# Attention, routed experts and a ternary feed-forward on one core: silu as one ScalarE function in the shared experts, biases as one input row, a Gram matrix of two products, and new openings

### Which function is being tuned?

```python
xn = layernorm(x)
q, k, v = xn @ Wq.T + bq, xn @ Wk.T + bk, xn @ Wv.T + bv
s = ((sigmoid(norm(q) @ norm(k).T / 16 - log(2048)) @ v) @ Wo.T + bo) * layerscale
g = silu(routed_16_experts_top4(xn) + silu(xn @ G.T) * (xn @ U.T) @ Dn.T)
x = x + s * g
xn = layernorm(x)
sc = xn @ K.T                               # bank of 2048 keys
s = gelu(sc / |sc| * sqrt(2048)) @ V
g = silu(gelu(xn @ ternary(W1).T + b1) @ ternary(W2).T + b2)
x = x + s * g
```

### What does the change do?

- The shared experts' silu is one ScalarE function, `Silu`, in place of a sigmoid and a product on DVE; that product, its buffer and its semaphore go. ACT loads the table of `Silu` ahead of the first one, and of `Sigmoid` again behind the last stored rows.
- `biasz`, `bias3`, `ones_x` and the two bias matmuls of `project` go. The normalised rows sum to zero over their features, so feature 0's column may be taken off every other column of a weight (`take_first`), and the row of feature 0 in `xT` is set to ones (times `X_S`) by POOL (`bias_row`), with the biases in its weight row. For Wq and Wk that row is written from `bqk`; bv is put into column 0 of Wv ahead of the product with Wo.
- `gram_part` makes high by high (`gram_ps`) and high by low (`cross_ps`) alone. ACT copies the latter as fp16 (`cross_m`), and six small matmuls by an identity add it and its transpose.
- Opening: the third chunk of x is loaded ahead of the large weights, the fourth ahead of the shared ones; the addition of EPS goes to POOL; the statistics of the first four chunks are taken ahead of the first low part.
- First projection: DVE takes the statistics of tiles 0 and 1, and ACT the values' high halves, ahead of the last stored rows of the shared experts. POOL scatters nothing beside tiles 0 to 3, and 16 rows instead of 20 beside all; 28 instead of 27 tiles' rows are left for the attention.
- After the second attention: the last rows of s lie in `xr` and not where the norm of chunk 1 is written, so that this norm doesn't wait for their store; POOL's product for chunk 2 waits for the first chunk's low halves; chunk 1's first half is turned ahead of the feed-forward steps; DVE's waits for stores stand later.

```diff
-        bias_step = sem("bias_step")
+        less_first = sem("less_first")
+        ones_row = sem("ones_row")
@@
-                   [reg_e[:, lo:lo + 1024].rearrange("p (m d) -> p m d", d=D) for lo in (4608, 7168)]]
+                   [reg_e[:, 4608:5632].rearrange("p (m d) -> p m d", d=D), xr[:, :, :]]]
@@
             load(st_rw, a["L0_ffn_router_weight"], "rw")
+            load_x_all(2)
             load(st_wq, rows(a["L0_attn_Wq"]), "qk")
...
             load(st_wv, rows(a["L0_attn_Wv"]), "o_v")
-            load_x_all(2)
+            load(bvf[:, :], a["L0_attn_bv"].rearrange("(t p) -> p t", p=P), "vb", allow_slow_non_contiguous=True)
+            load_x_all(3)
@@
             def ln_rows(c, i, g, more):
+                pool.wait_ge(ln["mv"], at(c))
+                pool.wait_ge(ln["xn"], at(2 * (c - 2) + 1))
+                pool.tensor_scalar(ve[:, i, :], mv[:, i, :, 1], EPS, None, ALU.add).then_inc(ln["ve"], 1)
                 pool.wait_ge(ln["ve"], at(c))
@@
+            def bias_row(b):
+                pool.wait_ge(rt_mm, NCH)
+                pool.wait_ge(shx["gu"], at(SX // B * (b + 1) - 1))
+                for h in range(2):
+                    pool.memset(xT[h][0:1, 0, b * S:(b + 1) * S], 0.0 if h else X_S).then_inc(ones_row, 1)
+            by(pool, SX, 4, shared_lo, pauses={SX // B: lambda: bias_row(0)})
@@
-            beside = [0, 0] + [1 if t < 4 or t % 2 else 2 for t in range(2, S // P)]
+            beside = [0] * 4 + [2 - t % 2 if t < 12 else 1 for t in range(4, S // P)]
@@
+            pool.wait_ge(q4["l1"], at(1))
             gated(2)
@@
-                pe.matmul(s_bank[i % 4][:, :], ones_x[:, :], biasz[:, 0:2 * D], start=True, stop=False)
...
-                pe.matmul(v_ps, ones_x[:, :], biasz[:, 2 * D:3 * D], start=True, stop=False)
@@
-            gram_part([m for m in range(NB // P) if m % KN < 2], True, False)
+            for y, ps in ((1, cross_ps), (0, gram_ps)):
+                gram_part(ps, y, [m for m in range(NB // P) if m % KN < 2], True, False)
             pe.wait_ge(late_out, len(late))
             for b in range(2):
                 turn_x(0, b, s_bank[2 + b])
-            gram_part([m for m in range(NB // P) if m % KN >= 2], False, True).then_inc(gram_mm, 1)
+            others = [m for m in range(NB // P) if m % KN >= 2]
+            gram_part(cross_ps, 1, others, False, True).then_inc(gram_mm, 1)
+            gram_part(gram_ps, 0, others, False, False)
+            pe.wait_ge(gram_hi, 1)
+            for k in range(KC):
+                pe.matmul(gram_ps[:, k, :], ident_m[:, :], cross_m[:, k, :], start=False, stop=False,
+                          skip_group_check=True)
+                for n in range(KC):
+                    mm = pe.matmul(gram_ps[:, k, n * P:(n + 1) * P], cross_m[:, n, k * P:(k + 1) * P], ident_m[:, :],
+                                   start=False, stop=(k == KC - 1 and n == KC - 1), skip_group_check=True)
+            mm.then_inc(gram_mm, 1)
@@
-                    act.activation(sx_sg[:, e, :], s_bank[2 * e][:, :], ACT.Sigmoid, scale=1.0 / QK_PS
+                    act.activation(sx_sg[:, e, :], s_bank[2 * e][:, :], ACT.Silu, scale=1.0 / QK_PS
@@
+                act.wait_ge(shx["lo"], at(SX - 1))
+                for t in range(2):
+                    values_hi(0, t, t)
                 for h in range(2):
                     rows_out(NCH - 1, h)
+                act.activation(thr[:, 0:1], onesf[:, 0:1], ACT.Sigmoid)
@@
+            norm_x1(1)
             sigmoid_step(S // CW, 2)
+            act.activation(ident_m[:, :], ident[:, :], ACT.Copy, scale=MIX_S)
+            act.wait_ge(gram_mm, 1)
+            copy(cross_m[:, :, :], cross_ps, 1.0 / MIX_S, gram_hi)
             act.activation(thr[:, 0:1], onesf[:, 0:1], ACT.Gelu)
-            act.wait_ge(at_mix[1].stored[1], at_mix[1].st(S // CW // 2))
-            norm_x1(1)
@@
+            def take_first(w):
+                for t in range(KC):
+                    ins = dve.tensor_scalar(w[:, t, 1:D], w[:, t, 1:D], w[:, t, 0:1], None, ALU.subtract)
@@
             x_moments(0)
-            x_moments(1, lambda: shifts(0, 0, ln, 2))
-            shifts(1, 1, ln, 2)
-            x_moments(2)
+            for c in range(1, 3):
+                x_moments(c, lambda: shifts(c - 1, (c - 1) % 2, ln, 2))
+            dve.wait_ge(ld["qk"], 16 * 2)
+            for w in (st_wq, st_wk):
+                take_first(w).then_inc(less_first, 1)
+            x_moments(3)
@@
-                    dve.tensor_tensor(sx_t1[:, e, :], sx_sg[:, e, :], s_bank[2 * e][:, :], ALU.mult
-                                      ).then_inc(shx["t1"], 1)
-                    dve.scalar_tensor_tensor(out=sx_hh[:, e, :], in0=sx_t1[:, e, :], scalar=H_S / (QK_PS * QK_PS),
+                    dve.scalar_tensor_tensor(out=sx_hh[:, e, :], in0=sx_sg[:, e, :], scalar=H_S / QK_PS,
@@
-                gate(dve, before)
-                if b == 1:
+                if b == 0:
+                    dve.wait_ge(shx["lo"], at(SX - 1))
+                    dve.wait_ge(shx["dn"], at(2 * (NCH - 2) + 1))
+                else:
+                    gate(dve, before)
                     gate(dve, end_late)
@@
                 row_moments(0, 0)
                 row_moments(1, 1)
+                if b == 0:
+                    gate(dve, before)
```

148 lines of the change are left out of this document (66 added, 82 removed).

### Where does the old version spend its time?

One profiled execution on the slowest core, in us unless ns is written; L12 is line 12 of the kernel. 1 busy time (PEld: TensorE's weight loads), 2 busy tenths in 40 slices (PEclk: granted clock), 3 DMA queues, 4 the chain that ended last, 5 costly groups with the idle time before them and its releaser, 6 DMA issues.

```text
span 1256.6 us, 26657 instructions
## 1 busy us (share of the span) xinstructions
PE 1213.6 (97%) x8985; PEld 868.5 (69%) x8986; DVE 892.8 (71%) x1913; ACT 555.5 (44%) x1044; POOL 426.0 (34%) x391
## 2 busy tenths in 40 slices
PE   4899999999999999999999999999999999999998
PEld 3556667676688888866666667777766666666665
DVE  7897867565467766668899888999755455545554
ACT  6534643333266666656333334766632222222221
POOL 3332777776309180045777761231000000000000
PEclk9899999999999999999999999999999999999999
DMA  9898323333288666521566556442111011101100
GB/s 288 262 391 328 98 102 110 130 123 121 85 261 263 193 192 192 183 89 45 149 200 203 166 184 231 134 135 68 66 54 51 1 51 51 51 0 50 51 18 17
DMA packets 134063, 169.22 MB, mean 135 GB/s; under 512 B 12197, under 2 KB 121914, under 8 KB 131674
## 3 DMA queue, kind: packets, MB, share of 16 engines
q1 hardware_dynamic: 117386, 130.21, 31.7%
q0 software_dynamic: 12368, 33.70, 8.4%
q10 hardware_dynamic: 4224, 4.19, 1.0%
HBM read 84.18 MB, written 83.89 MB: 134 GB/s over the span
## 4 chain that ended last, share of the span: by engine, by line
PE 82%; DVE 7%; issue 5%; POOL 3%; ACT 2%; DMA 2%; SPq 0%; DVEq 0%; POOLq 0%; ACTq 0%
PE bank L1191 28%; PE sums L1238 24%; PE bank L1117 8%; PE sums L1205 5%; PE sums L1127 4%; PE bank L1097 3%; PE bank L1034 2%; PE sums L1366 2%; PE sums L1050 1%; POOL xg_d L821 1%; PE sums L1040 1%; DVE reg_e L2088 1%; PE sums L1069 1%; PE bank L1160 1%; PE bank L1059 1%
## 5 line engine op out<-in xcount | busy, mean ns | idle before, releaser
L2098 DVE TENSOR_SCALAR reg_w<-reg_w 128x512 f16<-128x512 f32 x320 | 146.8, 459 | 218.9 <-ACT reg_w L1590 218.5
L1238 PE MATMUL sums<-reg_v,reg_w 128*128 128x256 f16 x2304 | 282.4, 273 | 0.0
L1238 PEld LDWEIGHTS sums<-reg_v,reg_w 128*128 128x128 f16 x2304 | 225.4, 98 | 66.1
L1768 DVE SCALAR_TENSOR_TENSOR reg_w<-reg_w 128x512 f16<-128x512 f32 x320 | 223.1, 697 | 11.0
L1191 PE MATMUL bank<-reg_qk 128*128 128x512 f16 (+1 forms) x768 | 186.6, 379 | 0.0
L1191 PE MATMUL bank<-reg_qk,kbT 128*128 128x512 f16 (+1 forms) x768 | 186.6, 379 | 0.0
L1590 ACT ACTIVATE reg_w<-bank 128x512 f32<-128x512 f32 x128 | 76.5, 597 | 245.1 <-PE bank L1191 244.9
L1590 ACT ACTIVATE reg_w<-bank,nlogs 128x512 f32<-128x512 f32 x128 | 88.0, 688 | 179.2 <-PE bank L1191 172.8
L844 POOL DMA_INDIRECT reg_e<-yg_d,slot_i x128 | 131.0, 1023 | 46.5 <-issue 34.1
L839 POOL DMA_INDIRECT xg_d<-xr,icol x108 | 108.8, 1008 | 48.4 <-issue 26.4
L1191 PEld LDWEIGHTS bank<-reg_qk,kbT 128*128 128x128 f16 x768 | 75.1, 98 | 63.3
(11 more groups left out here) (242 smaller groups left out, 1739.8 us busy)
## 6 DMA issues: line engine op xcount, KB each, us to landing
xg_d<-kbT SPq DMA_DIRECT2D x18, 1024.0 KB, 5.5
xin<-xg_d SPq DMA_DIRECT2D x72, 256.0 KB, 2.8
yg_d<-xr SPq DMA_DIRECT2D x72, 256.0 KB, 2.2
reg_qk<-in_L_attn_x_dram SPq DMA_DIRECT2D x8, 512.0 KB, 8.2
sh_d<-xin SPq DMA_DIRECT2D x16, 256.0 KB, 3.2
xr<-xn_d SPq DMA_DIRECT2D x32, 128.0 KB, 2.1
reg_e<-sh_d SPq DMA_DIRECT2D x32, 128.0 KB, 2.7
moe_d<-reg_e SPq DMA_DIRECT2D x32, 128.0 KB, 2.0
```

The source lines that it names most:

```text
L1238: mm = pe.matmul(a_bank[2 * i + q // 2][:, (q % 2) * D:(q % 2 + 1) * D], part[:, j % 4, q * P:(q + 1) * P], m.second(y, j), start=(j == 0 ...
L1768: ins = dve.scalar_tensor_tensor(out=out_ap, in0=in_ap, scalar=scale, in1=hi_ap, op0=ALU.mult, op1=ALU.subtract)
L2098: dve.tensor_scalar(ah[:, j % 4, :], att[:, j % 2, :], m.split, None, ALU.mult).then_inc(m.hi_done, 1)
```

### How fast was the old version?

| | |
|---|---|
| median of three executions | 1259.47 us |
| the profiled execution's own time | 1259.82 us |
| its span, first to last instruction | 1256.6 us |
| PE busy | 1213.6 us, 97% of the span |
| DVE busy | 892.8 us, 71% |
| ACT busy | 555.5 us, 44% |
| POOL busy | 426.0 us, 34% |
| mean granted clock of TensorE | 0.995 |

### Did it help?

New time over old: 0.9853, so faster.

The changed kernel takes 1240.01 us (median of 5 executions, 1239.44 to 1242.71) against 1258.75 (5 executions): a ratio of 0.9853, 95% interval 0.9839 to 0.9866, which is 18.7 us less. The forecast was 1243.0 with a range of 1236 to 1251. The profiled executions have spans of 1256.6 and 1238.2 us, and the table splits the 18.4 between them at places where both run the same instruction (gains are taken before rounding).

A forecast was written before the change was run, and what follows sets the result against it. PE was taken to bound the kernel, with 82% of the span; other engines' work counts only where PE waits. Terms 0.7 + 6.4 + 4.4 - 2.5 + 3.7 + 3.9 = 16.6 off 1259.8 gave 1243, range 1236 to 1251.

The forecast's parts named there:

- Opening: Start to first gate product: earlier third chunk and changed DVE work gain 0.7 us, bounds 1.0 lost to 2.5 gained.
- the replay: Opening, instruction by instruction: DVE 1.0 to 1.5 us ahead in the middle, ACT's order leaving 0.7 in the last chunks.
- Shared experts: First gate product to last down: without DVE's product PE sets the pace; gain 6.4 us, bounds 3 and 7.6.
- The 1.2 us of waits that I left: Shared experts: of PE's 7.0 us of waits, 1.2 stay for first routing stages longer than their cover.
- First projection: Last down to last power: earlier statistics and norms shorten 44.5 us to 40.0; gain 4.4, bounds 2 and 6.
- DMA rival: Zero fill, stores and experts' weights end no earlier than before, near 129, losing most early gains: 1250; chance 0.14.
- The attention's end: Four more scatters, 6.1 us, exceed the slack of 3.6 before the first slots: 2.5 us lost, bounds 0 and 4.
- The slower rival: Attention's scatters: slack used up, each 0.1 us more per tile costs 2.8; 1264 at 6.85; chance of slower 0.03.
- Second projection: Without bias matmuls tiles go from 2.71 to 2.49 us, four to 2.39; gain 3.7, bounds 1 and 5.1.
- the ring: Projection tiles: shift, ACT's norm and copy, DVE's low half wait on each other, holding 2.71: 1247; chance 0.12.
- Join: Behind the second attention: fewer Gram matmuls and earlier norm start the feed-forward's second stage sooner; gain 3.9, bounds 2 and 5.
- the rival built on it: Two new table loads on ACT: each could cost up to another 1.3 us by draining the engine: 1246; chance 0.05.

The follow-up runs named there:

- run 3: The changed kernel with two idle matmuls more per projected tile, the size of the removed bias matmuls: 1246.24 us, ratio 0.9894.
- run 4: The changed kernel with the Gram matrix of three products again, the new order of the join kept: 1245.00 us, ratio 0.9881.
- run 2: The kernel before with Silu in place of sigmoid and DVE's product, its table loads included, nothing else changed: 1253.97 us, ratio 0.9962.
- run 6: The changed kernel with the loads of x in the old order, behind the weights: 1242.97 us, ratio 0.9874.
- run 7: The changed kernel with the fourth chunk's statistics back behind the first chunk's low halves: 1240.01 us, ratio 0.9850.
- run 5: The changed kernel with the norm of chunk 1 waiting for the store of the last rows of s again: 1251.22 us (8 executions), ratio 0.9942.
- run 8: The changed kernel with the old scatter list beside the first projection, 20 rows from tile 2 on, 108 scatters left for the attention: 1244.73 us, ratio 0.9886.
- run 10: The changed kernel without the copy of scatter indices and with no scatters beside the first projection, all 128 in the attention: 1237.29 us, ratio 0.9829.
- run 12: The changed kernel once more, with no edit: 1241.95 us, ratio 0.9860.
- run 1: The changed kernel with the shared experts' sigmoid and DVE's product back: 1246.15 us, ratio 0.9894.
- run 9: The changed kernel with the attention's scatters taking indices from slot_i itself, without the copy of four per tile: 1238.43 us, ratio 0.9837.
- run 11: The changed kernel with POOL's product for chunk 2 not held back until the first chunk's low halves are made: 1242.34 us, ratio 0.9874.

### Why was the prediction right, and where not?

**Reading of the bound.** It held: the parts that took work from PE where PE never waits (second projection, Gram matrix) gave their full price, 3.6 and 3.0 us as runs 3 and 4 show, and the parts that took work from DVE or POOL gave what PE had waited for.

**Opening.** This is the term that was mis-sized: 0.7 forecast, with 2.5 as its upper end, and 2.6 between the two profiles. The step that failed is the last of the replay, that "in the last chunks ACT's order leaves 0.7". At the fourth chunk's shift DVE's lead was 2.06 us (19.97 for 22.03), where the replay had 1.0 to 1.5, and from the last shift to the first gate product it is 6.56 us before and 6.55 after, so ACT's order took nothing away, and DVE's lead came through whole. Part of that lead is work: from the fourth chunk's shift to the last's it is 15.47 us before and 14.93 after, so 0.5, in all profiles that I compared. The rest is landing of loads, which varies from one execution to the next. The old opening shows 44.06 and 42.84 (run 2), the new one 41.44 to 42.81 in ten profiles, 41.8 on average. Between the averages (43.45 of the two old ones) lie 1.6 us, so by this estimate, which has only two old profiles on one side, 1.0 of the 2.6 is the chance of two executions. The order of the loads has most of it (run 6), the order of the statistics none (run 7). The lower clock at the stage's start, which 7 of the 12 profiles with the new opening or most of it show, gives 0.6 to 1.4 us of it back where the stage's code is the changed kernel's (runs 5, 6, 8, 10 and 12). Whether the new opening causes it was not tried, and two old profiles are too few to tell.

**Shared experts.** 5.7 for 6.4. Silu alone is worth 5.3 (run 2), and 4.8 when it is taken away again (run 1, less the clock's part). The picture of DVE at 4.15 and PE at 3.90 per half is what runs 1 and 2 show. The 1.2 us of waits that I left were 1.7 (66.9 + 2.6 less PE's own work of 62.4, 1.5 and two projections of 1.95), which is most of the difference.

**First projection.** The last power came 5.0 us sooner behind the last `down`, where I said 4.4, but 0.9 of it didn't reach the first scores (4.1); 0.7 of this comes back right behind them, where PE's wait for the last tile's norm falls from 1.10 to 0.45. My reason for the shorter stretch was that statistics and norms of tiles 0 and 1 are ready earlier. Run 8 shows that this alone is worth nothing: with a scatter at tile 2, POOL waits until the last zeros and the first load of `xr` have landed. What I put down as a price, the later start of the list, is what lets the rest through. The prediction has no row of that wait, but the trace of the kernel before did show it:

```profile
129.41 1.22 POOL L821 DMA_INDIRECT xg_d<-xr,slot_i  x1 [2.64 <-ACT kbT L1629]
```

ACT's norm, which the row names, is not what POOL waited for: the chain of that profile comes to this scatter by the load of `xr`, issued at 122.02 and landed 6.4 us later. So up to 2.6 of the 5.0 us that I put down to earlier statistics are this wait; how much exactly was not tried. The DMA rival (0.14) was right in that the fill and the load behind it can hold POOL there, and wrong in its condition, that they end no earlier than before: the last zeros landed at 128.0 before (issued at 120.53, 7.5 us) and at 120.4 after (112.23, 8.2 us), since each piece of them is issued behind a stored result and moves with PE. The first scatter now comes 1.5 us behind that, at 121.86, without a wait for it.

**The attention's end.** Forecast -2.5, bounds 0 and 4. The table has -1.3, but in it stands the 0.7 of the last tile's norm. Against the 180.3 of runs 9 and 10, which have no wait for the slots, the changed kernel lost 1.9 (182.2), and the other profiles with 112 scatters and their indices' copy 1.0 to 5.2. One execution's value was never to be had closer than that: the slack is used up, and (1.542 - 1.525) x 112 is 1.9 us, between the paces of the first profile and of run 4. The slower rival had this mechanism, and run 4 shows it at 0.07 us per tile. Run 9 takes it away altogether.

**Second projection.** 3.6 for 3.7. The rival that the ring holds 2.71 is out: tiles behind the first ones take 2.45 to 2.56, more than PE's 2.39, and the idle matmuls of run 3 bring 2.71 back.

**Join.** 3.8 for 3.9. Of the three parts, the two-product Gram matrix is worth 3.0 (run 4), the held product 2.0 (run 11), the norm free of the store much more (run 5). They add up to more than 3.8 since each holds only while the others stand: what is undone becomes the one that sets the join. Without the two-product Gram matrix all the rest gains 0.8 (14.4 in run 4 for 15.2 before).

**Table loads.** The load at 42.33 begins 0.02 us behind the end of the instruction before it and takes 1.28; the one at 111.80 ends where the dummy begins, at 113.09. The norm behind it starts at 113.20. The Trainium skill ("ScalarE: Activation LUTs", section "What ACT_TABLE_LOAD costs") adds a drain of about 1.38 us for each switch; this trace shows none at either, and the rival built on it is out. Ahead of both loads ACT runs until 0.02 us before, nothing stands between the second one and its dummy, and the 0.62 us behind the first one, which the profile puts down to PE, leave no room for 1.38.

### What carries over to other kernels?

Before a price is put on work that an engine no longer does, ask who waited for it: here PE's work paid in full, DVE's only up to the point where PE took over, and POOL's scatters decided how much of a lead gained earlier came through. When two sides are within a few tenths of each other, as the scatters and the attention were, one profile gives a sample and not a value; look for what makes slack there, such as a copy on the critical queue that another form of the instruction doesn't need (run 9, 1238.43 us for 1240.01 and 1241.95 of the changed kernel). A wait in the trace whose named cause had long been done, such as POOL's 2.64 us ahead of the first scatter, is worth following back along the chain before the forecast. And a part of a change that looks like a price may be what makes room for the gain: take it back alone before it is called one.

### What did the runs show of the hardware that I had not expected?

- The granted clock of TensorE fell to 0.50 (1.2 of 2.4 GHz) behind a wait of 5.72 us in run 5 (eight products of 512 columns in 3.62 us for 1.89), towards it behind a wait of 3.53 in run 4 (0.57 from 330 to 332), and at the start of the shared experts in 7 of 12 profiles (0.50 to 0.70 from 42 to 46), where PE had been busy for 0.8 to 2.0 us in each 2. Behind the waits of 1.51 and 2.23 for the slots (first profile, run 12) it stayed at 1.00. With the same code in the shared stage it made 0.6 to 1.4 us of it.
- A DMA's landing varies enough to be seen in the time: the first gate product of the same opening starts between 41.44 and 42.81. A store of 512 KB took 7.5 us from issue until ACT could go on (run 5), and 5.5 in the kernel before. The first 128 KB load of `xr`, behind 1 MB of zeros, took 6.4 and 6.9 us (before, run 8), where the median one takes 2.1.
- A scatter that takes its indices from the wide tile goes as fast (0.96 us) as one with a copy of four, and saves 0.8 us of waiting per tile.
- DVE's product of 128 x 512, twice, takes 3.33 us for 1.29 while POOL's product of 128 x 1024 runs beside it. Run 11 brought that back at will.
